# Non-local block with whole-sample norm on one core: the mean of z from column sums of Wz and sums of y, its squares by ScalarE

### Which function is being tuned?

```python
t = einsum('oc,bchw->bohw', Wt, x)          # x: (16, 1024, 32, 32), Wt, Wp, Wg: (512, 1024)
p = einsum('oc,bchw->bohw', Wp, x)
g = einsum('oc,bchw->bohw', Wg, x)
# over all n of an image, order 0..2, alpha_o**2 = (2*GAMMA)**o / o! * exp(-2*GAMMA)
att = einsum('bkn,bn->bk', p_taylor, gf)    # alpha_o * p**o, times g, summed
y   = einsum('bk,bkn->bn', att, t_taylor)   # att_0*a0 + att_1*a1*t + att_2*a2*t**2
z   = einsum('oc,bchw->bohw', Wz, y)        # Wz: (1024, 512)
mu  = mean(z, axis=(1, 2, 3)); var = mean((z - mu) ** 2, axis=(1, 2, 3))
out = (z - mu) * rsqrt(var + 1e-5) * gn_w[c] + gn_b[c] + x
```

### What was edited?

- The mean of z over an image is no longer taken from z. The multiplication that makes y (in `u_to_w`) also accumulates the sum of each y tile; these sums, weighted with column sums of Wz (computed once, from a second load of Wz transposed), give the sum of z, which one matmul sums over partitions. That matmul stands in `t_group(b + 1, 0)` behind k == 2, and in the last image in z stage 2.
- `bn_stats` and `bn_aggr` on VectorE are gone. ScalarE computes Square(z + st) with st the negative mean, with an accumulated sum for each of the 16 tiles of an image; VectorE adds the 16 sums, and a matmul sums them over partitions, in `t_group(b + 1, 1)` behind k == 2.
- In the last image VectorE makes the sums of y blocks in place of GpSimd, z stage 6 runs tile by tile, and rows 4 to 7 of the image before it are scaled and stored later, together.
- In the first image the sum and the split of one weight block (s4) come two and one stages later, and two buffers change places.

```diff
@@ -103,7 +103,7 @@
             split_b = phase1.enter_context(nc.sbuf_tensor("split_b", [P, 16, HALF], FP32R))
 
             flat_t = phase1.enter_context(nc.sbuf_tensor("flat_t", [P, 36, HALF], FP32))
-        sum67, p1_buf, sum6 = flat_t[:, 20:24, :], flat_t[:, 24:28, :], flat_t[:, 28:32, :]
+        sum6, p1_buf, sum67 = flat_t[:, 20:24, :], flat_t[:, 24:28, :], flat_t[:, 28:32, :]
 
         a21_raw, a11_raw, a12_raw, a22_raw = (flat_t[:, i:i + 4, :] for i in (20, 24, 28, 32))
         tmp_a, tmp_b = flat_t[:, 32:34, :], flat_t[:, 34:36, :]
...
@@ -234,7 +244,9 @@
         block = ctx.enter_context(nc.Block())
 
         LAST = NB - 1
-        ST_STEPS = 5
+        ST_STEPS = 3
+        SQUARES = MZ * NH
+        COUNT = CIN * HW
 
...
@@ -317,11 +329,13 @@
 
             def body(b):
                 first = isinstance(b, int) and b == 0
+                if first:
+                    sp.wait_ge(rowsum_ready, 1)
+                    for i, buf in enumerate((fin_0, fin_1)):
+                        sp.dma_start(buf[:, :, :], wzt_v[:, 2 * i:2 * i + 2, :]).then_inc(wzt_landed, 16)
                 for q in range(3):
                     load_x(b + 1, 0, q)
-                if first:
-                    sp.wait_ge(rowsum_ready, 1)
-                else:
+                if not first:
                     load_res(b - 1, NFIN)
                     load_res(b - 1, NFIN + 1)
                 load_x(b + 1, 0, 3)
...
@@ -403,9 +419,10 @@
                 for j in range(STAGES):
                     stage(b, j, odd)
 
-            def stat_means(b, bank):
+            def stat_mean(b, bank):
 
                 pe.wait_ge(ones_ready, 1)
+                pe.wait_ge(z1_copied, SET * b + 1)
                 pe.wait_ge(st_lo_ready, 2 * b + 1)
                 nc.tensor.matmul(bank[:, 0:2], ones_r[:, :], st_split[:, 0:2], start=True, stop=True).then_inc(st_summed, 1)
 
@@ -414,7 +431,7 @@
                 pe.wait_ge(st_lo_ready, 2 * b + 2)
                 nc.tensor.matmul(bank[:, 2:4], ones_r[:, :], st_split[:, 2:4], start=True, stop=True).then_inc(st_summed, 1)
 
-            def t_group(b, h, use, stat_bank=None):
+            def t_group(b, h, use, squares_bank=None, mean_bank=None):
 
                 half = 2 * b + h
                 for k in range(KX):
@@ -440,10 +457,10 @@
                             mm.then_inc(t_done, 1)
                     if k % 2 == 1 and k < KX - 1:
                         mm.then_inc(x_used, 1)
-                    if stat_bank is not None and k == 2:
-                        stat_means(b - 1, stat_bank)
-                    if stat_bank is not None and k == 4:
-                        stat_squares(b - 1, stat_bank)
+                    if squares_bank is not None and k == 2:
+                        stat_squares(b - 1, squares_bank)
+                    if mean_bank is not None and k == 2:
+                        stat_mean(b - 1, mean_bank)
                     if isinstance(b, int) and b == 0 and h == 0 and k == KX // 2:
 
                         pe.wait_ge(consts_ready, 1)
@@ -456,6 +473,17 @@
 
                 use = banks[(odd + (j in (2, 4, 6))) % 2]
                 at = z_order(b).index(j)
+                if last and j == STAGES - 1:
+                    pe.wait_ge(y_lo_ready, KZ * (STAGES * b + at) + KZ)
+                    for i in range(SET):
+                        pe.wait_ge(z_read, z_read_at(b, j - 2) + i + 1)
+                        for k in range(KZ):
+                            slot = 2 * ((at + odd) % 2) + k
+                            mm = three_pass(use[i][:, :], wz_split[:, 4 * j + k, i * P:(i + 1) * P],
+                                            wz_split[:, 4 * j + KZ + k, i * P:(i + 1) * P],
+                                            y_hi[:, slot, :], y_lo[:, slot, :], False, k == KZ - 1, True)
+                        mm.then_inc(z_done, 1)
+                    return
                 for k in range(KZ):
                     if isinstance(b, int) and b == 0:
                         pe.wait_ge(az_lo_ready, KZ * AZ_ORDER.index(j) + k + 1)
@@ -470,6 +498,8 @@
                                     pe.wait_ge(st_step, ST_STEPS * b)
                         elif k == 0 and j == 1:
                             pe.wait_ge(z1_copied, SET * b + i + 1)
+                            if i == 0:
+                                pe.wait_ge(st_step, ST_STEPS * b + 1)
                         elif k == 0 and j == 2:
 
                             pe.wait_ge(w_ready, SET * (2 * b + (1 if last else 2)) + i + 1)
@@ -483,6 +513,8 @@
                                         k == 0 and j in Z_OPENS, k == KZ - 1, j not in Z_OPENS)
                         if k == KZ - 1:
                             mm.then_inc(z_done, 1)
+                    if last and j == 2 and k == 0:
+                        stat_mean(b, banks[odd][0])
 
 
             pg_image(0, 0)
@@ -496,7 +528,7 @@
                 t_group(b, 1, banks[1 - odd], None if first else banks[odd][0])
                 z_stage(b, 0, odd, last)
                 if not last:
-                    t_group(b + 1, 0, banks[1 - odd])
+                    t_group(b + 1, 0, banks[1 - odd], None, banks[odd][0])
                 for j in z_order(b)[1:]:
                     z_stage(b, j, odd, last)
 
@@ -508,7 +540,6 @@
                 body(2 * c + 1, 1)
             body(LAST - 1, 0)
             body(LAST, 1, last=True)
-            stat_means(LAST, banks[0][0])
             stat_squares(LAST, banks[0][0])
 
 
...
@@ -670,6 +702,23 @@
                         act.wait_ge(fin_scaled, MZ * (b - 1) + i + 1)
                     nc.scalar.copy(z_sb[:, SET + i, 0:HALF], banks[odd][i][:, :]).then_inc(z1_copied, 1)
 
+            def squares(b, j, tiles=range(SET)):
+
+                half = 0 if j in (2, 5) else 1
+                for i in tiles:
+                    m = i if j in (2, 6) else SET + i
+                    act.wait_ge(z_read, z_read_at(b, j) + i + 1)
+                    if j == 2 and i == 0:
+                        act.wait_ge(st_step, ST_STEPS * b + 1)
+                        if not (isinstance(b, int) and b == 0):
+                            act.wait_ge(var_summed, b)
+                    done = SQUARES * b + SET * (2, 4, 5, 6).index(j) + i
+                    if not (isinstance(done, int) and done == 0):
+                        act.wait_ge(z_squared, done)
+                    nc.scalar.activation(squared[:, :], z_sb[:, m, half * HALF:(half + 1) * HALF], ACT.Square,
+                                         bias=st[:, 1:2],
+                                         accum_out=square_part[:, 8 * half + m:8 * half + m + 1]).then_inc(z_squared, 1)
+
             def finish(b, n0, n1):
 
                 last = isinstance(b, int) and b == LAST
@@ -723,6 +772,8 @@
             def body(b, odd, last=False):
                 first = isinstance(b, int) and b == 0
 
+                if not first:
+                    squares(b - 1, 6)
                 split_x(b, 1, 2)
                 if first:
                     act.wait_ge(az_landed[3], 16)
@@ -743,9 +794,8 @@
                     y_split(b, 2, odd)
                     copy_z1(b, odd)
                     y_split(b, 1, odd)
-                    finish(b - 1, 4, 5)
                     y_split(b, 3, odd)
-                    finish(b - 1, 5, MZ)
+                    finish(b - 1, 4, MZ)
                 else:
                     split_x(b + 1, 0, 1)
                     copy_z1(b, odd)
@@ -764,8 +814,12 @@
                         split_x(b + 1, 1, j - 3)
                     if not (last and j == 3):
                         y_split(b, j, odd)
+                    if j in (5, 6):
+                        squares(b, 2, (2 * j - 10, 2 * j - 9))
                 if not last:
                     y_split(b + 1, 0, 1 - odd)
+                squares(b, 4)
+                squares(b, 5)
 
             body(0, 0)
             body(1, 1)
@@ -774,6 +828,7 @@
                 body(2 * c + 1, 1)
             body(LAST - 1, 0)
             body(LAST, 1, last=True)
+            squares(LAST, 6)
             finish(LAST, 0, MZ)
 
 
...
@@ -825,14 +880,15 @@
                     if k == 0:
                         dve.wait_ge(p1_copied, SET * b + SET)
                         if isinstance(b, int) and b == 0:
-                            dve.wait_ge(a_summed, 3 * KB)
+                            dve.wait_ge(a_summed, 2 * KB)
                         else:
                             dve.wait_ge(pair_summed, 8 * b)
                     add_bank(b, what, p1_buf, sum6, k, odd)
                 elif what == P67_SUM:
                     if k == 0:
                         if isinstance(b, int) and b == 0:
-                            dve.wait_ge(a_summed, 2 * KB)
+                            dve.wait_ge(a_summed, 3 * KB)
+                            dve.wait_ge(a_lo_ready, KB * A_ORDER.index(2) + KB)
                         else:
```

(176 more changed lines are left out.)

### What did one profiled run look like?

How to read it: one execution, slowest core, us unless ns; L and a number is a source line. 1 busy time by engine, 2 the same in 40 slices (tenths; PEclk the granted TensorE clock), 3 DMA queues, 4 the chain that set the end, 5 groups by cost and what they waited for, 6 DMA issues and landing times.

```text
span 2589.6 us, 34413 instructions
## 1 busy us (share of the span) xinstructions
PE 2544.3 (98%) x11170; PEld 2092.8 (81%) x11170; DVE 1938.1 (75%) x2888; ACT 876.4 (34%) x1295; POOL 640.5 (25%) x455
## 2 busy tenths in 40 slices
PE   7999999999999999999999999999999999999995
PEld 5888888888888888888888888888888888888884
DVE  8776677777667777666867778777887777877788
ACT  4222222222222222222424433443334433344333
POOL 2442234433224444223102210222102221122203
PEclk9999999999999999999999999999999999999998
DMA  3212111111111111121415543454435544355334
GB/s 130 82 49 65 66 49 65 49 47 50 65 51 63 49 49 49 65 65 49 146 70 191 175 135 116 160 195 152 140 114 178 187 142 137 129 184 180 136 140 162
DMA packets 111341, 279.82 MB, mean 108 GB/s; under 512 B 7840, under 2 KB 7840, under 8 KB 111264
## 3 DMA queue, kind: packets, MB, share of 16 engines
q1 hardware_dynamic: 93984, 216.04, 25.5%
q10 hardware_dynamic: 17280, 62.92, 6.0%
HBM read 211.82 MB, written 67.11 MB: 108 GB/s over the span
## 4 chain that ended last, share of the span: by engine, by line
PE 92%; DVE 5%; ACT 1%; issue 0%; POOL 0%; ACTq 0%; DVEq 0%; POOLq 0%
PE bank_a L366 16%; PE bank_b L366 15%; PE bank_a L368 15%; PE bank_a L367 15%; PE bank_b L367 15%; PE bank_b L368 15%; DVE flat_t L817 1%; DVE split_b L799 1%; DVE fin L1040 0%; DVE flat_t L805 0%; DVE split_a L786 0%; DVE y_lo L940 0%; DVE x_raw L1040 0%; DVE z_sb L964 0%; ACT fin L681 0%
## 5 line engine op out<-in xcount | busy, mean ns | idle before, releaser
L799 DVE TENSOR_TENSOR split_b<-flat_t,split_b 128x512 fp32r<-128x512 f32 x448 | 407.4, 917 | 334.0 <-ACT split_b L545 334.0
L1219 POOL TENSOR_TENSOR flat_t<-flat_t 128x512 f32<-128x512 f32 x248 | 405.4, 1657 | 781.6 <-DVE split_b L799 740.5
L545 ACT CAST split_b<-flat_t 128x512 fp32r<-128x512 f32 x448 | 279.2, 623 | 874.8 <-PE bank_a L368 431.0
L366 PE MATMUL bank_a<-split_b,split_a 128*128 128x512 f32 x768 | 301.2, 392 | 8.1 <-DVE split_b L799 7.3
L366 PE MATMUL bank_b<-split_b,split_a 128*128 128x512 f32 x768 | 300.3, 391 | 6.2 <-DVE split_a L786 3.3
L367 PE MATMUL bank_a<-split_b,split_a 128*128 128x512 f32 x768 | 299.8, 390 | 0.0
L368 PE MATMUL bank_a<-split_b,split_a 128*128 128x512 f32 x768 | 299.5, 390 | 0.0
L367 PE MATMUL bank_b<-split_b,split_a 128*128 128x512 f32 x768 | 298.9, 389 | 0.0
L368 PE MATMUL bank_b<-split_b,split_a 128*128 128x512 f32 x768 | 298.9, 389 | 0.0
L1247 POOL TENSOR_TENSOR y_raw<-y_raw 128x512 f32<-128x512 f32 x128 | 205.5, 1636 | 331.0 <-DVE y_raw L933 254.7
L621 ACT CAST x_hi<-x_raw 128x1024 fp32r<-128x1024 f32 x128 | 134.9, 1055 | 335.7 <-PE bank_a L368 179.4
(11 more groups left out here) (126 smaller groups left out, 4958.6 us busy)
## 6 DMA issues: line engine op xcount, KB each, us to landing
x_raw<-in_x_dram SPq DMA_DIRECT2D x132, 512.0 KB, 3.9
flat_t<-in_x_dram SPq DMA_DIRECT2D x61, 1024.0 KB, 5.0
fin<-in_x_dram SPq DMA_DIRECT2D x120, 512.0 KB, 4.9
out_dram<-fin ACTq DMA_DIRECT2D x116, 512.0 KB, 4.0
flat_t<-in_x_dram SPq DMA_DIRECT2D x4, 512.0 KB, 9.7
flat_t<-in_wpg_t_dram SPq DMA_DIRECT2D x4, 512.0 KB, 10.5
z_sb<-in_wt_t_dram SPq DMA_DIRECT2D x4, 512.0 KB, 5.4
z_sb<-in_wz_t_dram SPq DMA_DIRECT2D x4, 512.0 KB, 6.5
```

Source lines behind the costliest of these rows:

```text
L366: nc.tensor.matmul(bank, hi_w, hi_x, start=first, stop=False, skip_group_check=resumed)
L545: nc.scalar.copy(b_hi[:, k, :], flat_t[:, 4 * B_FROM[j] + k, :]).then_inc(b_hi_ready, 1)
L799: nc.vector.tensor_tensor(b_lo[:, k, :], flat_t[:, 4 * B_FROM[j] + k, :], b_hi[:, k, :].bitcast(FP32), ALU.subtract).then_inc(b_lo_ready, 1)
L1219: nc.gpsimd.tensor_tensor(d, i0, i1, op).then_inc(b_summed, 1)
```

### How fast was the old version?

| | |
|---|---|
| median of 3 runs | 2591.83 us (2591.61 to 2592.29) |
| the profiled execution | 2591.77 us, span 2589.6 us |
| TensorE busy | 2544.3 us (98%) |
| VectorE busy | 1938.1 us (75%) |
| ScalarE busy | 876.4 us (34%) |
| GpSimd busy | 640.5 us (25%) |
| mean granted TensorE clock | 0.995 |

### What happened to the run time?

Slower: a run takes 1.6% more time than it did.

The changed kernel takes 2633.94 us (median; 2633.61 to 2634.68) against 2591.72 us of the kernel before: ratio 1.0165, 95% interval 1.0153 to 1.0177. It is slower by 42 us. Its profiled execution has a span of 2632.6 us, against 2589.6 us.

The account below looks back on a forecast made before the run. TensorE, busy for 98% of the span, was taken to bound the kernel. From 2592 us: +52 for waits at k == 2, -6 at the tail, -2 at the head, giving 2636 us, range 2608 to 2664.

Parts of the forecast that it names:

- the slow clock: Behind the new waits at k == 2, the granted clock might drop, making the loss more than +52 us; no size given.
- TensorE bounds: Within an image, TensorE is busy 98% of the span, so work taken from VectorE or ScalarE buys nothing.
- A wait in images 1 to 15, behind k == 2: The variance matmul, moved to k == 2, makes TensorE wait for its data in images 1 to 15, +52 us.
- Its length: At k == 2, TensorE passes at 1684.3 but data comes at 1687.8: about 3.5 us a wait, +52 us.
- A floor of 1.8 us a wait: At k == 2, even if the squares end before the x cast is due, 1.8 us remain, +27 us.
- The ends: Tail: variance about 6 us earlier. Head: sum and split of s4 come later on VectorE, estimated -2 us.
- The wait of 3.5 us in the last image: In the last image it stays: VectorE takes over the y sums there and reads z no earlier.

### Why was the prediction right, and which of its terms were not?

The prediction was 2636 us, slower, because a matmul that sums the variance moves, from behind the fifth block of the t product's second half (k == 4) to behind the third (k == 2), a place that TensorE reaches before the matmul's data is ready. The kernel took 2634 us, and that is the main cause: with this matmul alone put back from k == 2 to k == 4, the changed kernel took 2581.6 us, 52 us less, and the 15 waits of TensorE (35.3 us) were gone. That the total came within 2 us is luck, though: the waits were forecast 17 us too long in all, and the slow clock, left out of the sum, cost about as much.

- **TensorE bounds, so work moved between VectorE and ScalarE buys nothing within an image.** Right to 0.1 us an image. VectorE lost 135 us of work and ScalarE gained 204 us, and with the matmul at k == 4 images lie 81.9 us apart against 82.0 us before.
- **A wait in images 1 to 15, behind k == 2.** Right in number and place: 15 waits, and none at another place in the steady images. The matmul for the mean, at its new place, never waits.
- **Its length, 3.5 us each, 52 us in all.** This term was mis-sized. I took 0.95 us for each of the twelve squares, with its accumulator read, that ScalarE makes ahead of the x cast; in ScalarE's loop they start every 0.85 us (0.72 us and 0.19 us, overlapping). With that, the x cast starts only about 0.2 us later than with ScalarE idle, not 1.6 us. Six waits are 1.57 us, four 1.8 to 2.3 us, and five 3.3 to 3.6 us, these five only because ScalarE idles 2.0 us at the jump back to the start of its loop, which I hadn't foreseen. With ScalarE's loop written out these gaps vanished and no wait was above 2.3 us, yet that kernel took 2632.5 us: its squares start every 0.91 us, all 15 waits are 2.0 to 2.3 us, and the clock fell behind ten of them. In the changed kernel all 15 waits together are 35.3 us.
- **A floor of 1.8 us a wait from the place alone, even if the squares end before the x cast is due.** Somewhat too high: with four squares left out ScalarE was ready in time, each wait was 1.35 to 1.40 us, and images came 1.6 to 1.9 us apart more than with the matmul at k == 4. From the start of the x cast to the end of the split it was 4.0 us, as the instructions overlap, where the sum of their lengths had given 4.3, and TensorE came 2.7 us after that start, not 2.4. That kernel took 2606.0 us: the place alone costs 24 us (25 without the 1 us that the missing squares save at the tail), and the squares in front of the chain, with the loop's gap and the slow clock behind, the rest of the 52 us.
- **The slow clock.** It was named as a risk and left out of the sum, and it should have been in it. Behind eight of the 15 waits, those of 2.05 to 3.63 us, TensorE ran at the lower level, 1.2 GHz, for most of the next 4 us. Seven of them are followed by another of the 15 places, so that their cost can be read off the distance: 1.7 to 1.9 us, and once 3.1 us, against 0.2 to 0.4 us for the restart behind a wait that kept the clock. From the first to the last of the 15 places this is 15.7 us together. It stands in for most of what the waits fell short of 52 us. The trace before had such a case: a wait of 3.5 us near the end and a granted clock of 0.53 in the 3.6 us behind it. The Trainium skill, "TensorE: Matmul & The Clock Gate", section "HAM oscillation — how this bites in real kernels", describes a pattern of this kind, a wait in every round of a loop that sends the next round off at the slow clock, so that the drop is paid in each round and not once. The trace here agrees in part: eight drops in 15 images, and none behind the seven shorter waits.
- **The ends.** At the tail 6 us were forecast and 5.0 us measured: the squares run 0.91 us apart there and end 2.1 us after the last read of z (2614.58 against 2612.47). The wait of 3.5 us in the last image stayed, at 3.3 us, as forecast. The reason given was that VectorE makes the y sums there; in the trace it is four rows of the image before, scaled (4.9 us), and one y sum (1.3 us) that VectorE does right before that read, and no run parts the two. At the head, TensorE reaches its place in image 1 at 1354.0 us (1356.30 less the wait of 2.29) against 1356.0 us before: -2.0 us, as forecast; its waits in the first 100 us come to 12.1 us against 14.0. Which of the edits at the head brought this is not shown, as no run took one back.

The sum as measured, in the traces: -2.0 us to the first place, +49.9 us from there to the last one (35.3 us of waits, 15.7 us of slow clock and restarts, -1.2 us of slightly shorter images), -4.8 us behind it, the eighth drop of the clock included: +43 us, against the 43.0 us between the spans.

### What carries over to other kernels?

Where the bounding engine runs without a gap, price a change not by the work that it moves but by each place at which that engine can now come too early: add up the chain in front of the new wait from the trace, event by event, and compare it with the moment when the engine passes. A small matmul that nobody needs soon belongs as late as its user allows; here two k blocks (5.4 us) later took 52 us off, and no wait came up elsewhere for it. And count for a repeated wait of TensorE, besides its length, the slow clock that may follow: behind waits of 2.05 us and more it mostly did here, at 1.7 to 1.9 us each time, restart included, and once 3.1 us.

### What did the runs show of the hardware?

- ScalarE's jump back to the start of a loop left it idle for 2.0 us (five times, marked "issue"); without the loop it was gone. In the kernel before, the jump falls, by the order of the code, between the last y cast of an image and the x cast that opens the next, where ScalarE stood idle (9.7 us in the image looked at) until TensorE released that cast.
- The same chained square with its accumulator read took 0.85 us from start to start inside the loop and 0.91 us in straight code, though both instructions last as long (0.72 and 0.19 us). Why is open.
- The clock fell behind waits of TensorE of 2.05, 2.25, 2.29 and 3.3 to 3.6 us, and did not behind others of 1.35, 1.57, 1.80, 1.98, 2.03 and 2.11 us, with nearly gapless work of some 80 us between them. Waits of the same 2.25 us had both outcomes: with ScalarE's loop written out it fell behind ten of twelve of 2.25 to 2.26 us. What decides it is open.
